# First attention of a fused kernel: the top-32 mask applied to transposed exponentials, scores and exponentials one tile further ahead, row maxima and mask factors moved to the end

## The chip, the cores and the metric

The kernel runs on one core of one Trainium2 chip. The metric is the device time of one execution, in microseconds (us). The engines of the core are TensorE (PE; its weight loads are listed as PEld), VectorE (DVE), ScalarE (ACT), GpSimd (POOL) and SyncE (SP), and each works through its own queue in order. They meet at semaphores.

## The reference, cut to what matters

Two layers of gated attention and feed-forward on x of shape 2 x 1024 x 256. The change is in the first attention, which has 8 heads of width 32 and 64 keys, and keeps of each row of probabilities those whose `attention_weight` is among the 32 largest:

```
scores = einsum('bhqd,bhkd->bhqk', qh, kh)
probs  = softmax(scores, axis=-1)
rank   = argsort(argsort(-attention_weight, axis=-1), axis=-1)
probs  = probs * (rank < TOP_K)                       # TOP_K = 32
probs  = probs / (sum(probs, -1, keepdims=True) + 1e-5)
out    = einsum('bhqk,bhkd->bhqd', probs, vh)
out    = layernorm(out) * gamma + beta
```

The first feed-forward then quantises its input by one scale, the largest |x| of the whole tensor, so nothing of it can begin before the last row of the first attention is done.

## The kernel before, in words

The 2048 rows are 16 tiles (NT = 16) of 128 rows. The program is written out by hand for each engine: a loop over `it` issues, in a fixed order, the steps of several tiles at once (a step of tile `it+1` beside one of tile `it-1`). That written order and the semaphores are all that sets the order of the work.

For one tile t of the first attention:

- DVE finds a value between the 32nd and 33rd largest weight of each head: `halve` (pairwise larger and smaller halves, two `TENSOR_TENSOR`s, L1412 and L1413), `best` (MAX8, L1424) and `drop` (MATCH_REPLACE8, L1430) in two rounds, `cut_pairs` (L1437) and `cut_least` (L1443). POOL subtracts it from the weights (`exceed`, L551, tile `over`). PE transposes `over` (L752), ACT takes the sign and the relu of it (L1171, L1172, tile `signsT`), and PE counts, by matmuls with the constant matrix `count_m`, how many keys rank ahead of each key (`count`, bank 4).
- ACT normalises the rows (`norm0`, L1109), PE transposes them (L733), ACT copies them to `xT` (`evac_x`, L1135), PE multiplies by the keys (scores, L710 `bank<-K,xT`), DVE takes the row maxima (`score_max`, L1457) and ACT the exponentials `e0` with their sums (L1180, 8 activations).
- DVE compares the count with 32 and multiplies the exponentials (`keep`, L1452, tile `p0`). PE transposes `p0` (L781), ACT copies the result (`p0T`, L1165), PE multiplies by the values (L710 `bank<-V,EPB`), DVE divides (`kept_sum`, `kept_inverse`, `output`) and takes the statistics (`output_stats`, `output_moments`). POOL makes the inverse deviation (`rstd`, three small operations), ACT normalises (`o_t`), POOL multiplies by gamma and adds (L568, L570), DVE takes the statistics of the sum (`x1_stats`, `x1_moments`), POOL `rstd` again, ACT writes the normalised rows `XN`, and DVE takes the largest |XN| of the tile (`x1_absmax`, L1501).

After the loop DVE reduces the 16 maxima (L1630), PE spreads the result and the feed-forward starts. The loop also carries side work: transposes of weights on PE and their copies on ACT, rounding of weights on ACT (`it` 4 to 6), key matrices on POOL, the mask factors of the second attention on DVE (`mask_factor`, L1533 to L1536) and the transposed mask (L868, L1215).

Of the kernel before, what the change touches and what calls it, by code (L numbers as in the profile page):

```python
# [26 lines left out]
def flamingo_kernel(nc, x, ctx_in, fside, mask, g_xattn, g_ffn, gamma0, beta0, clip_x, clip_down, w_gate, w_up,  # L27
# [51 lines left out]
    with ExitStack() as stack:  # L79
# [61 lines left out]
        ssum = sb("ssum", [P, 2, H0])  # L141
# [59 lines left out]
        key_i = R[0:1, 9504:10016].bitcast(I32)  # L201
        key_row = R[0:1, 10016:10272].bitcast(BF16)
        one_row = R[0:1, 10272:10336].bitcast(BF16)
# [7 lines left out]
        p0 = PB[:, :, 0:512]  # L211
# [72 lines left out]
        p0_tr = sem("p0_tr")  # L284
        p0T_ready = sem("p0T_ready")
# [187 lines left out]
        def _(pool):  # L473
# [25 lines left out]
            def keys0(b):  # L499
                for c in range(DC):  # L500
# [16 lines left out]
            nc.gpsimd.memset(one_row, 1.0)  # L517
            link(nc.gpsimd.iota(key_i.rearrange("p (h k) -> p h k", h=H0), pattern=[[0, H0], [1, S2]], base=0,
                                channel_multiplier=0))
            nc.gpsimd.tensor_copy(key_row, key_i)  # L520
# [16 lines left out]
            rstd(0, 2, 3, 1e-5, rs0_ready)  # L537
            pool.wait_ge(ld_ctxd, 16 * 4)
# [17 lines left out]
            for it in range(NT + 4):  # L556
# [8 lines left out]
                if 0 <= t < NT - 1:  # L565
# [66 lines left out]
                t = it + 3  # L632
# [3 lines left out]
                if 0 <= t < NT:  # L636
                    rstd(2, t, t + 1, 1e-5, rs1_ready)
                if it + 1 < NT:
                    exceed(it + 1)
                t = it - 1  # L640
                if 0 <= t < NT:
                    rstd(1, t, t + 1, 1e-5, rso_ready)
            for q, k in enumerate(GU):
# [64 lines left out]
        def _(pe):  # L708
# [15 lines left out]
            def queries0(t):  # L724

                u, b = t % 2, t // TB
# [3 lines left out]
                if t >= 2:  # L730
                    pe.wait_ge(signsT_ready, t - 1)
                for c in range(DC):
                    last = nc.tensor.transpose(PS[6][:, c * P:(c + 1) * P], xn_t[:, u, c * P:(c + 1) * P], ident[:])  # L733
                last.then_inc(x_tr, 1)
                pe.wait_ge(xT_ready, t + 1)
                if t % TB == 0:
                    pe.wait_ge(k0_ready, b + 1)
                if t >= 2:
                    pe.wait_ge(exp0, t - 1)
                    pe.wait_ge(nmax0, t - 1)  # L740
                for c in range(DC):
                    last = matmul(PS[u][:, c * HC0 * S2:(c + 1) * HC0 * S2], xT[:, u, c], K0[:, b, c])
                last.then_inc(scores0, 1)

            def over_transpose(t):

                pe.wait_ge(over_ready, t + 1)
                pe.wait_ge(xT_ready, min(t + 2, NT))
                if t == NT - 1:
# [5 lines left out]
            def count(t):  # L755
# [5 lines left out]
                matmul(PS[4][:], one_row, key_row, start=True, stop=False)  # L761
                pe.wait_ge(signsT_ready, t + 1)
                for j in range(KP0):
                    for g in range(2):
                        last = matmul(PS[4][:, j * P:(j + 1) * P], signsT[:, t % 2, g, j * P:(j + 1) * P], count_m[:, g],
                                      start=False, stop=(j == KP0 - 1 and g == 1))
                last.then_inc(counted, 1)

            queries0(0)
            ffn_bank = PS[5][:].bitcast(BF16)  # L770
            for it in range(NT + 1):
                if it + 1 < NT:
                    queries0(it + 1)
                t = it - 1
                if 0 <= t:
                    u, b = t % 2, t // TB
                    pe.wait_ge(p0_ready, t + 1)
                    if t >= 1:
                        pe.wait_ge(p0T_ready, t)
                    for j in range(KP0):  # L780
                        last = nc.tensor.transpose(PS[2][:, j * P:(j + 1) * P], p0[:, u, j * P:(j + 1) * P], ident[:])  # L781
# [1170 lines left out]
```

## Time and profile before

| | |
|---|---|
| median of 3 runs | 579.56 us (577.45 to 581.29) |
| the profiled execution | 580.11 us, of which the span of the trace is 578.0 us |
| busy in the span | PE 446.4, DVE 441.9, ACT 347.1, POOL 335.7 us |
| mean granted TensorE clock | 0.813 |

Read it as follows. The busy times are averages over stages that have different limits, so none of them says what the first attention costs. That stage fills the first 192 us of the span. The trace is read stage by stage below.

### The profile page before, as it was taken

To read this page: it belongs to the slowest core of one execution; us is meant where nothing else is said; L and a number is where in the kernel's file an instruction comes from. 1 tells how busy PE (TensorE), PEld (TensorE's weight loads), DVE (VectorE), ACT (ScalarE), POOL (GpSimd) and SP (SyncE) were. 2 spreads that over 40 slices of the span, in tenths; PEclk is the share of its full clock that TensorE was granted. 3 is DMA by queue.
4 is the path that set the end of the run, shared out by engine and by line. 5 is a ranking of instruction groups with operands and counts; after the bars stand their busy time and mean duration, and the time that the engine had idled before them with its cause. 6 is when DMAs were issued, how large, how long until landed. Compare 5 with 4: busy or idle time off the path is not lost.

```text
span 578.0 us, 11713 instructions
## 1 busy us (share of the span) xinstructions
PE 446.4 (77%) x3070; PEld 352.2 (61%) x3073; DVE 441.9 (76%) x2041; ACT 347.1 (60%) x927; POOL 335.7 (58%) x574
## 2 busy tenths in 40 slices
PE   3657695787785788679997987629999999999900
PEld 2445474565564333357886866514999999999900
DVE  6999999999993479867999999870356565666626
ACT  3564897676666598715776654221677777777600
POOL 7467767867865143554331455474377777777630
PEclk9985577555565799977999899657999999999965
DMA  9950200100000000009920000001122222222139
GB/s 240 260 113 19 60 20 21 36 19 19 2 1 2 0 1 1 1 16 359 381 93 20 21 20 21 19 12 28 39 69 73 74 75 73 74 66 71 55 121 346
DMA packets 49807, 42.51 MB, mean 74 GB/s; under 512 B 29288, under 2 KB 43280, under 8 KB 49360
## 3 DMA queue, kind: packets, MB, share of 16 engines
q1 hardware_dynamic: 44256, 29.40, 17.3%
q0 software_dynamic: 4768, 10.28, 5.7%
q10 hardware_dynamic: 720, 2.10, 0.9%
q8 instruction: 26, 0.43, 0.3%
q14 instruction: 37, 0.30, 0.2%
HBM read 32.07 MB, written 9.70 MB: 72 GB/s over the span
## 4 chain that ended last, share of the span: by engine, by line
DVE 59%; PE 12%; issue 9%; POOL 8%; ACT 5%; DVEq 3%; DMA 3%; SPq 0%; POOLq 0%; ACTq 0%
PE bank L710 11%; DVE R L1424 7%; DVE EPB L1430 6%; DVE oT L1827 5%; POOL rsx L695 4%; DVE wT L1902 3%; DVE nmax L1707 3%; DVE o_t L1891 3%; DVE st L1915 2%; DVEq L1889 2%; DVE EPB L1710 2%; DVE tmp L1910 2%; DMA WR<-result 2%; POOL rsx L694 2%; DVE EPB L1413 1%
## 5 line engine op out<-in xcount | busy, mean ns | idle before, releaser
L710 PEld LDWEIGHTS bank<-xT,EPB 128*128 128x128 f32 x624 | 75.6, 192 | 3.5 <-issue 1.6
L710 PE MATMUL bank<-xT,EPB 128*128 128x128 f32 x624 | 76.1, 275 | 1.1 <-ACT xT L1358 1.1
L710 PE MATMUL bank<-R,K 128*128 x312 | 73.6, 379 | 0.0
L485 POOL TENSOR_SCALAR rs<-mv 128x1 f32<-128x1 f32 (+1 forms) x68 | 16.3, 239 | 78.4 <-DVE mv L1385 32.7
L710 PEld LDWEIGHTS bank<-R,K 128*128 128x128 f32 x312 | 56.3, 190 | 6.1
L1902 DVE SCALAR_TENSOR_TENSOR wT<-tmp,mvx,R 128x256 f32<-128x256 f32 x39 | 19.7, 504 | 43.5 <-POOL rsx L695 43.5
L1424 DVE MAX8 R<-EPB 128x8 f32<-128x32 f32 x512 | 52.4, 175 | 0.1
L703 POOL DMA_INDIRECT wT<-tokens,tab x39 | 41.4, 1062 | 15.5 <-DMA tab<-slot_table 8.1
L688 POOL DMA_INDIRECT result<-wT,tab x39 | 40.0, 1025 | 12.1 <-issue 10.6
L710 PE MATMUL bank<-K,xT 128*128 128x256 f32 x64 | 31.3, 640 | 20.3 <-ACT xT L1135 20.3
L1355 ACT ACTIVATE EPB<-WR 128x1024 f32 x39 | 42.1, 1078 | 6.3 <-DVE tile_r L1879 6.1
L1346 ACT ACTIVATE K<-bank,b1T 128x128 f32<-128x128 f32 x156 | 44.3, 372 | 1.1 <-PE bank L710 1.1
L486 POOL TENSOR_TENSOR rs<-rs,minus_half 128x1 f32<-128x1 f32 (+1 forms) x68 | 41.6, 611 | 5.7
L710 PE MATMUL bank<-V,EPB 128*128 128x66 f32 x128 | 28.5, 395 | 19.2 <-ACT EPB L1165 19.2
L1358 ACT ACTIVATE xT<-bank 128x256 f32<-128x256 f32 x39 | 15.0, 384 | 47.1 <-PE bank L1068 47.1
L1430 DVE MATCH_REPLACE8 EPB<-R,EPB 128x32 f32<-128x32 f32 x256 | 41.7, 175 | 0.0
L710 PEld LDWEIGHTS bank<-V,EPB 128*128 128x128 f32 x128 | 25.7, 298 | 24.6 <-ACT EPB L1165 24.6
L1180 ACT ACTIVATE EPB<-bank,nmax 128x64 f32<-128x64 f32 x128 | 38.1, 322 | 3.9 <-DVE nmax L1457 3.9
L1109 ACT ACTIVATE XN<-X,nb,rs 128x256 f32<-128x256 f32 x32 | 19.0, 595 | 30.8 <-POOL nb L488 30.8
L672 POOL DMA_INDIRECT slot_table<-pair,slot x32 | 31.5, 983 | 9.5 <-issue 8.9
L710 PEld LDWEIGHTS bank<-K,xT 128*128 128x128 f32 x64 | 17.8, 306 | 28.9 <-ACT xT L1135 26.3
L710 PE MATMUL bank<-ones_b,ident_b 128*128 128x512 bf16 x87 | 24.7, 449 | 11.2 <-DVE tile_r L1879 5.7
(270 smaller groups left out, 1280.8 us busy)
## 6 DMA issues: line engine op xcount, KB each, us to landing
WR<-in_fside_Bx8xSxS_dram SPq DMA_DIRECT2D x16, 256.0 KB, 3.2
WR<-in_L_ffn_w_dram SPq DMA_DIRECT2D x2, 2048.0 KB, 12.1
R<-in_L_ffn_w_dram SPq DMA_DIRECT2D x2, 2048.0 KB, 21.4
X<-in_x_dram SPq DMA_DIRECT2D x4, 512.0 KB, 5.5
tokens<-XN SPq DMA_DIRECT2D x16, 128.0 KB
WR<-result SPq DMA_DIRECT2D x3, 512.0 KB, 7.1
WR<-result ACTq DMA_DIRECT2D x3, 512.0 KB, 7.5
out_dram<-X SPq DMA_DIRECT2D x3, 512.0 KB, 6.3
```

The lines of the kernel that those rows point to most:

```text
L486: link(nc.gpsimd.tensor_tensor(r, r, minus_half[:, 0:t1 - t0], ALU.pow))
L672: nc.gpsimd.indirect_dma_start(out=table[:, :], out_offset=bass.IndirectOffsetOnAxis(ap=slot[:, k, t:t + 1], axis=0), in_=pair[:, k, t], i ...
L688: nc.gpsimd.indirect_dma_start(out=y_d[:, :], out_offset=result(k), in_=y_t[:, k % NY], in_offset=None).then_inc(y_stored[k % NY], 16)
L703: nc.gpsimd.indirect_dma_start(out=xt[:, k % NXT], out_offset=None, in_=xn_d[:, :], in_offset=token(k)).then_inc(ld_xt[k % NXT], 16)
L710: return nc.tensor.matmul(out, lhsT, rhs, start=start, stop=stop)
L1180: last = nc.scalar.activation(e0[:, u, h * S2:(h + 1) * S2], PS[u][:, h * S2:(h + 1) * S2], ACT.Exp, bias=nmax[:, u, h:h + 1], accum_out=s ...
L1346: last = nc.scalar.activation(hT[:, k % 2, c * P:(c + 1) * P], PS[1 + k % 2][:, c * P:(c + 1) * P], ACT.Gelu, bias=b1T[:, bass.ds(e, 1), c])
L1355: nc.scalar.activation(w1c[:, k % 2], w1s[:, bass.ds(e, 1)].rearrange("p a c f -> p (a c) f"), ACT.Copy).then_inc(w1c_ready, 1)
L1424: last = V.max(tops[:, a, h, 8 * r:8 * r + 8], halves[:, t % 2, a, h])
L1430: last = V.match_replace(halves[:, t % 2, a, h], tops[:, a, h, 0:8], halves[:, t % 2, a, h], LOWEST)
L1827: link(V.reciprocal(out, PS[6][:, D:2 * D]))
L1902: link(V.scalar_tensor_tensor(y_t[:, j % NY], tmp[:, v], mvx[:, v, 0:1], flat(lgs[:, bass.ds(e, 1)]), ALU.subtract, ALU.mult))
```

## The change

- **Count.** The one-row matmul that put each key's index into the bank, and the eight small matmuls behind it, become two matmuls with `count_m` as weights and `signsT` (512 columns) as the moving operand. The count comes out transposed (keys on partitions). The index of the key is now in the limit it is compared with: `limit`, one value for each partition, 32 minus the key's number.
- **Mask.** PE transposes the exponentials `e0` themselves (L765 in the new file), ACT copies them to `e0T`, and `keep` writes `p0T` directly. Nothing stands between `keep` and the product with the values. The number of transposes and copies is the same; they are done before the mask, not behind it.
- **Further ahead.** In iteration `it`, PE makes the scores of tile `it+2` (before: `it+1`), DVE the row maxima and ACT the exponentials of `it+1` (before: `it`). The sums `ssum` get four buffers. A fourth tile's statistics, the first two tiles' scores and tile 0's exponentials are done ahead of the loop.
- **Order on DVE.** `score_max` stands ahead of `norm0_stats`, `halve` late in the iteration, `output_moments` at its end. `x1_absmax` and `mask_factor` leave the loop. All maxima come after it, as groups of 4, 4, 6, 1 and 1 tiles. `exceed` of the last tile and the multiplication by gamma and sum of the last two (before: the last one) are done by DVE.
- **The end on PE and ACT.** The mask transposes come one iteration earlier (13 and 14).

PE in one tile period of the loop (the one that also transposes the last part of the down weights); `xn_t` are normalised rows, `EPB` holds p0 (before) or e0 (after), `R` the signs and the count matrix. Before:

```order
L733 MATMUL bank<-ident,xn_t 128x128 x2
L710 MATMUL bank<-K,xT 128x256 x2
L781 MATMUL bank<-ident,EPB 128x128 x4
L752 MATMUL bank<-ident,R 128x128 x4
L710 MATMUL bank<-V,EPB 128x66 x4
L710 MATMUL bank<-R 128x512
L710 MATMUL bank<-R 128x128 x8
L843 MATMUL bank<-ident_b,R 128x128 x4
```

PE in the same place now:

```order
L735 MATMUL bank<-ident,xn_t 128x128 x2
L745 MATMUL bank<-ident,R 128x128 x4
L713 MATMUL bank<-V,EPB 128x66 x4
L713 MATMUL bank<-K,xT 128x256 x2
L713 MATMUL bank<-R 128x512 x2
L765 MATMUL bank<-ident,EPB 128x128 x4
L856 MATMUL bank<-ident_b,R 128x128 x4
```

The transposes of `over` and the product with the values moved ahead of the scores, the transposes of the exponentials went behind the count, and nine matmuls of the count became two.

ACT at the start of the stage, from the copy of tile 1's transposed rows. Before:

```order
L1135 ACTIVATE xT<-bank 128x256
L1109 ACTIVATE xn_t<-X,nb,rs 128x256
L1124 ACTIVATE EPB<-EPB 128x256
L1171 ACTIVATE R<-bank 128x512
L1172 ACTIVATE R<-R 128x512
L1180 ACTIVATE EPB,ssum<-bank,nmax 128x64 x8
```

ACT in the same place now:

```order
L1148 ACTIVATE xT<-bank 128x256
L1122 ACTIVATE xn_t<-X,nb,rs 128x256
L1160 ACTIVATE EPB,ssum<-bank,nmax 128x64 x8
L1168 ACTIVATE EPB<-bank 128x512
L1148 ACTIVATE xT<-bank 128x256
L1193 ACTIVATE R<-bank 128x512
L1194 ACTIVATE R<-R 128x512
L1122 ACTIVATE xn_t<-X,nb,rs 128x256
L1160 ACTIVATE EPB,ssum<-bank,nmax 128x64 x8
L1137 ACTIVATE EPB<-EPB 128x256
```

The negation that `best` of tile 2 needs (L1124, now L1137) stood behind two copies, and stands behind two sets of exponentials, the copy of the transposed ones and the signs.

DVE from the last `cut_least` on. Before:

```order
L1443 TENSOR_REDUCE R<-R 128x8
L1480 TENSOR_TENSOR o_t<-bank,rden 128x256
L1501 TENSOR_REDUCE amax<-XN 128x1
L1485 BN_STATS st<-o_t 128x6
L1489 BN_AGGR mv<-st 128x2
L1452 SCALAR_TENSOR_TENSOR EPB<-bank,EPB 128x512
L1457 TENSOR_REDUCE nmax<-bank 128x8
L1493 BN_STATS st<-X 128x6
```

DVE in the same place now:

```order
L1471 TENSOR_REDUCE R<-R 128x8
L1479 TENSOR_TENSOR R<-WR,R 128x512
L1490 SCALAR_TENSOR_TENSOR EPB<-bank,R,EPB 128x512
L1538 TENSOR_REDUCE amax<-XN 128x4
L1504 SCALAR_TENSOR_TENSOR den<-ssum,bank 128x8
L1570 TENSOR_REDUCE vfac<-mask_b 128x16
L1510 RECIPROCAL rden<-den 128x8
L1571 TENSOR_SCALAR vfac<-vfac 128x16
L1517 TENSOR_TENSOR o_t<-bank,rden 128x256
L1490 SCALAR_TENSOR_TENSOR EPB<-bank,R,EPB 128x512
```

The output of tile 13 and the maxima of tile 15's scores moved ahead of this point; the subtraction for tile 15, the maxima of |XN| and the mask factors moved behind it.

The diff, cut to its core:

```diff
 @@ PE
+            def count(t):
+                ...
+                for g in range(2):
+                    last = matmul(PS[4][:], count_m[:, g], signsT[:, t % 2, g], start=(g == 0), stop=(g == 1))
+            def exp_transpose(t):
+                pe.wait_ge(exp0, t + 1)
+                if t >= 1:
+                    pe.wait_ge(e0T_ready, t)
+                for j in range(KP0):
+                    last = nc.tensor.transpose(PS[2][:, j * P:(j + 1) * P], e0[:, t % 2, j * P:(j + 1) * P], ident[:])
+            for t in range(2):
+                x_transpose(t)
+                scores_of(t)
+            exp_transpose(0)
             for it in range(NT + 1):
+                if it + 2 < NT:
+                    x_transpose(it + 2)
                 if it < NT:
                     over_transpose(it)
+                if 0 <= it - 1:
+                    values0(it - 1)
+                if it + 2 < NT:
+                    scores_of(it + 2)
                 if it < NT:
                     count(it)
+                if it + 1 < NT:
+                    exp_transpose(it + 1)
 @@ ACT
+                if it + 3 < NT:
+                    act.wait_ge(rs0_ready, it + 4)
+                    norm0(it + 3)
+                if it + 1 < NT:
+                    exponentials0(it + 1)
+                if it + 2 < NT:
+                    negate(it + 2)
+                if it + 1 < NT:
+                    evac_exp(it + 1)
 @@ DVE
             def keep(t):
                 dve.wait_ge(counted, t + 1)
-                dve.wait_ge(exp0, t + 1)
+                dve.wait_ge(e0T_ready, t + 1)
                 if t >= 2:
-                    dve.wait_ge(p0_tr, t - 1)
-                V.scalar_tensor_tensor(p0[:, u], PS[4][:], float(TOP), e0[:, u], ALU.is_lt,
-                                       ALU.mult).then_inc(p0_ready, 1)
+                    dve.wait_ge(pv0, t - 1)
+                V.scalar_tensor_tensor(p0T[:, u], PS[4][:], limit[:, 0:1], e0T[:, u], ALU.is_lt, ALU.mult).then_inc(p0_ready, 1)
-                if 4 <= it:
-                    last = x1_absmax(it - 4)
+            exceed_last(NT - 1)
+            keep(NT - 2)
+            x1_absmax(0, 4)
+            kept_sum(NT - 2)
+            mask_factor(0)
+            ...
+            x1_absmax(NT - 2, NT - 1)
+            x1_moments(NT - 1)
+            last = x1_absmax(NT - 1, NT)
```

## Rows read from the trace of the kernel before

**Rows 1.** Page, 40 slices: granted TensorE clock, tenths of full speed.
```profile
PEclk9985577555565799977999899657999999999965
```
**Rows 2.** Windows: stretch, length, busy time (instructions) of each engine, clock, DMA share, GB/s.
```profile
132.00:146.00 14.00, 11.58 (x50) 8.97 (x50) 14.00 (x111) 8.96 (x28) 10.62 (x21) 0.50 0.09 20
174.00:188.00 14.00, 7.87 (x47) 6.00 (x45) 5.10 (x17) 9.69 (x29) 8.08 (x18) 0.50 0.00 1
```
**Rows 3.** Groups of DVE instructions, 30 to 160 us: busy us, mean ns, idle before.
```profile
L1413 DVE TENSOR_TENSOR EPB<-WR 128x256 f32<-128x256 f32 x12 | 8.1, 671 | 0.0
L1501 DVE TENSOR_REDUCE amax<-XN 128x1 f32<-128x256 f32 x9 | 3.7, 408 | 0.0
```
**Rows 4.** Chain of work that ended last, DVE steps: start us, length us, what.
```profile
76.93 0.33 DVE amax L1501
...
111.17 1.12 DVE vfac L1533
112.29 0.59 DVE EPB L1452
...
127.13 0.59 DVE nmax L1457
...
137.74 0.59 DVE nmax L1457
```
**Rows 5.** Timeline of POOL and DVE where `halve` runs: start us, us, engine, line.
```profile
145.54 0.81 POOL L570 TENSOR_TENSOR X<-X,o_t 128x256 f32<-128x256 f32 x1
...
145.68 0.95 DVE L1413 TENSOR_TENSOR EPB<-WR 128x256 f32<-128x256 f32 x1
...
114.42 0.42 DVE L1413 TENSOR_TENSOR EPB<-WR 128x256 f32<-128x256 f32 x1
```
**Rows 6.** Timeline of PE over one tile period.
```profile
108.70 0.63 PE L733 MATMUL bank<-ident,xn_t 128*128 128x128 f32 x2
...
110.08 2.07 PE L710 MATMUL bank<-K,xT 128*128 128x256 f32 x4 [0.75 <-ACT xT L1135]
...
112.94 1.12 PE L781 MATMUL bank<-ident,EPB 128*128 128x128 f32 x4 [0.78 <-DVE EPB L1452]
...
113.85 1.06 PE L752 MATMUL bank<-ident,R 128*128 128x128 f32 x4
...
115.83 1.97 PE L710 MATMUL bank<-V,EPB 128*128 128x66 f32 x8 [0.92 <-ACT EPB L1165]
...
117.73 1.57 PE L710 MATMUL bank<-R 1*128 1x512 bf16 x9
...
119.09 0.85 PE L834 MATMUL bank<-ident_b,R 128*128 128x128 bf16 x6
```
**Rows 7.** Chain of work that ended last, ACT near the end of the stage.
```profile
176.23 2.46 ACT EPB L1180 x16
178.69 0.91 ACT mask_i L1215
...
181.12 0.49 ACT o_t L1109
```
**Rows 8.** Timeline just behind the stage: two forms near to the new ones.
```profile
190.09 3.15 PE L710 MATMUL bank<-ones_b,ident_b 128*128 128x512 bf16 x7 [5.47 <-DVE mv L1497]
...
199.52 0.75 DVE L1655 SCALAR_TENSOR_TENSOR R<-bank,sxgu,EPB 128x512 f32<-128x512 f32 x1 [3.05 <-ACT EPB L1261]
```
**Rows 9.** Chain and timeline of DVE and ACT at marks of the stage.
```profile
13.51 0.49 DVE L1437 SCALAR_TENSOR_TENSOR R<-R 128x128 f32<-128x128 f32 x1
...
170.18 0.29 DVE L1443 TENSOR_REDUCE R<-R 128x8 f32<-128x128 f32 x1
...
186.20 0.19 DVE mv L1489
...
187.75 0.61 ACT o_t L1109
...
192.40 0.17 DVE L1630 TENSOR_REDUCE sc<-amax 128x1 f32<-128x16 f32 x1
```

More of the change, by code:

```diff
@@ L516, in _ @@
             nc.gpsimd.memset(ident_b[:], 0.0)
[L517 to L520, printed above, removed]
+            for half in range(2):
+                link(nc.gpsimd.iota(key_i[half * S2:(half + 1) * S2], pattern=[[0, 1]], base=TOP, channel_multiplier=-1))
+            nc.gpsimd.tensor_copy(limit, key_i)
             link(nc.gpsimd.memset(count_m, 0.0))
@@ L555, in _ @@
             exceed(0)
-            for it in range(NT + 4):
+            for it in range(NT + 2):
                 t = it - 1
@@ L642, in _ @@
                     rstd(1, t, t + 1, 1e-5, rso_ready)
+                if it == NT - 1:
+                    rstd(2, NT - 3, NT - 2, 1e-5, rs1_ready)
+            for t in range(NT - 2, NT):
+                rstd(2, t, t + 1, 1e-5, rs1_ready)
             for q, k in enumerate(GU):
@@ new lines, in scores_of @@
+            def scores_of(t):
+                u, b = t % 2, t // TB
+                pe.wait_ge(xT_ready, t + 1)
+                if t % TB == 0:
+                    pe.wait_ge(k0_ready, b + 1)
+                if t >= 2:
+                    pe.wait_ge(exp0, t - 1)
+                for c in range(DC):
+                    last = matmul(PS[u][:, c * HC0 * S2:(c + 1) * HC0 * S2], xT[:, u, c], K0[:, b, c])
+                last.then_inc(scores0, 1)
+            for t in range(2):
+                x_transpose(t)
+                scores_of(t)
@@ L770, in _ @@
+            exp_transpose(0)
             ffn_bank = PS[5][:].bitcast(BF16)
             for it in range(NT + 1):
[L772 to L781, printed above, removed]
-                    last.then_inc(p0_tr, 1)
+                if it + 2 < NT:
+                    x_transpose(it + 2)
@@ L1141, in _ @@
             negate(1)
+            evac_x(1)
+            act.wait_ge(rs0_ready, 3)
+            norm0(2)
+            exponentials0(0)
+            evac_exp(0)
             bank = PS[5][:].bitcast(BF16)
-            for it in range(NT + 4):
-                if it + 1 < NT:
-                    evac_x(it + 1)
+            for it in range(NT + 2):
+                if it + 2 < NT:
+                    evac_x(it + 2)
                 t = it - 2
@@ L1548, in _ @@
             best(0, 0, 0)
-            for t in range(3):
+            for t in range(4):
                 norm0_stats(t)
@@ L1610, in _ @@
[L1610 to L1612 removed]
+                if 0 <= it - 1:
                     output(it - 1)
[L1614 to L1616 removed]
+                best(it + 1, 1, 1)
+                if 0 <= it - 1:
                     output_stats(it - 1)
+                cut_pairs(it + 1)
+                if 0 <= it - 1:
+                    output_moments(it - 1)
@@ L1618, in _ @@
+                cut_least(it + 1)
                 if it == 6:
@@ L1627, in _ @@
                                             ALU.add).then_inc(v1_ready, 1)
+            exceed_last(NT - 1)
[3 more added lines that the diff above has]
+            mask_factor(0)
+            kept_inverse(NT - 2)
+            mask_factor(1)
+            output(NT - 2)
+            keep(NT - 1)
+            output_stats(NT - 2)
+            mask_factor(2)
+            output_moments(NT - 2)
+            x1_stats(NT - 3)
+            mask_factor(3)
+            x1_moments(NT - 3)
+            kept_sum(NT - 1)
+            x1_absmax(4, 8)
+            kept_inverse(NT - 1)
+            add_late_output(NT - 2)
+            output(NT - 1)
+            x1_stats(NT - 2)
+            output_stats(NT - 1)
+            x1_moments(NT - 2)
+            output_moments(NT - 1)
+            x1_absmax(8, NT - 2)
+            add_late_output(NT - 1)
+            x1_stats(NT - 1)
+            link(x1_absmax(NT - 2, NT - 1))
+            x1_moments(NT - 1)
+            last = x1_absmax(NT - 1, NT)
             link(last)
```

233 lines of the change are left out of this document (103 added, 130 removed).

## Prediction, made before the changed kernel ran

> **What bounds the kernel now.** The reader should look first at where the stage ends and which engine is never idle in it. The stage that the change touches ends when DVE reduces the 16 maxima, at 192.4 us [rows 9]. Behind it the program is the same, so the change is worth what it moves that point by. The windows show two regimes. In the loop DVE is busy 14.00 of 14 us while PE has 11.6 and ACT 9.0 [rows 2]: DVE's own work sets the pace, and what is taken from DVE there comes off the time, but only as long as the others can follow. Behind the last `cut_least` (170.2 us [rows 9]) DVE is busy 5.10 of 14 us [rows 2]: there a chain that runs through all engines sets the pace, and DVE's work is free where it fits into its waits. I call 170.5, the end of that `cut_least`, T0, and take the sum in two pieces, up to T0 and from T0. For DVE steps I use the step lengths of the chain, not busy times, as neighbouring instructions overlap: the reduction of |XN| is busy 0.41 us, but moves the next start by 0.33 [rows 3, 4].
>
> **Up to T0.**
>
> - *Maxima of |XN|.* Ten of the 16 stand ahead of T0 (iterations 4 to 13): 10 x 0.33 = -3.3 us [rows 4]. No one waits for them there.
> - *Mask factors.* The first takes 1.12 us on the path [rows 4]; the three small ones behind it I put at 0.2 together. -1.3 us.
> - *`halve` held up by POOL.* The second instruction of `halve` took 0.42 us in one place and 0.95 us in another, there beside POOL's sum of the same size [rows 5]. Over 12 tiles it was busy 8.1 us [rows 3], against 12 x 0.42 = 5.0 undisturbed: 3.1 us lost. POOL's two 128x256 operations of a tile (gamma, sum) follow ACT's `o_t`, which follows the end of the DVE iteration. I lay them out at 3.0 to 4.5 us into the new iteration. `halve` moves from about 3.5 us into it to about 7.2, when POOL has only its 128x1 operations to do. -3.0 us; bounds 0 (held there too) and -3.1.
> - *`keep` with a limit in memory.* The old form takes 0.59 on the path [rows 4] and compares with a constant. The same shape with one value for each partition took 0.75 busy [rows 8]; I estimate +0.08 each, 14 of them ahead of T0: +1.1 us (bounds 0 and +2.2).
> - *Work that crosses T0.* `score_max` of tile 15 (0.59 [rows 4]) and `output`, its statistics and moments of tile 13 (about 0.75) now stand ahead of T0: +1.3 us. It isn't new work, the tail starts with less.
> - *A new wait at the start.* `best` of tile 2 needs its negation on ACT. That now stands behind a long row: `score_max(0)` can end at 15.0 us (`cut_pairs` at 13.5 [rows 9], 0.5 for the fourth tile's statistics, 0.9 for itself), then exponentials 2.46 [rows 7], transposes of them 1.1 [rows 6], copy 0.6, copy of tile 2's rows 0.4, transposes of `over` 1.1 [rows 6], signs 1.2, `norm0` 0.5, exponentials 2.4, negation 0.4: 25.1 us. DVE has work until 23.7 (15.1 + an iteration of 7.9 without `keep` + the first `best` 0.75). It waits 1.4 us; `kept_sum(0)` waits perhaps 0.3 more, since the transposes of `over(1)` stand behind tile 3's copy. +1.7 us (bounds 0.5 and 4).
> - *Can PE and ACT keep up?* The DVE period in the loop is now some 10.6 us (successive `score_max` at 127.1 and 137.7 [rows 4]). It becomes about 10.6 - 0.33 - 0.5 + 0.1 = 9.8. PE at the low clock (0.50 in the first of the windows [rows 2]) goes round in this ring: transposes of `over` 1.06, values 1.97, scores 2.07, count, transposes of exponentials 1.12, a weight transpose 0.85, transposes of rows 0.63 [rows 6] and ACT's copy 0.4. The count was 1.57 for nine matmuls; two of 512 columns are 2 x 0.44 = 0.9, by seven of them in 3.15 us [rows 8]. Sum 9.0, below 9.8. ACT's ring (copy, `over`, signs, `norm0`, exponentials, their transposes, copy, `XN`) adds to 7.7, plus up to 0.8 of side work. Both fit. Iteration 5 has 4 us of rounding and copies on ACT and two sets of matmuls on PE, and may overrun: +0.3 us net (bounds 0 and 2).
>
> Sum up to T0: -3.3 - 1.3 - 3.0 + 1.1 + 1.3 + 1.7 + 0.3 = -3.2, so T0 falls at 167.3 us.
>
> **From T0.** Before, 192.4 - 170.5 = 21.9 us. The new chain, in us behind T0. ACT enters it with a backlog: in iteration 14 it starts exponentials(15) at -4.8 (`score_max(15)` ends 4.0 us into that iteration of 8.8), 2.46, transposes 1.1, copy and `XN` 1.1, `b1T` 0.2, the mask transposes 1.1 on PE, their copy 0.9, the table load with its first use 1.5 (179.6 to 181.1 [rows 7]), `o_t(13)` 0.5, then the signs of tile 15, done at +5.4. Count 0.9: +6.3. DVE has used this time for `exceed_last`, `keep(14)`, four maxima, a mask factor and `output(14)`, done at +6.25. `keep(15)` +7.0, values 1.97 [rows 6] +9.0, four maxima meanwhile, the late sum of tile 14, `output(15)` and moments: +12.5. From moments to the normalised `o_t` 2.0 us (186.4 to 188.4 [rows 9]), hidden in part by six maxima: +14.4. Gamma, sum, statistics, one maximum, moments: +16.2. POOL and ACT again 1.9, the last maximum 0.4: +18.5. That is -3.4 us. What went out of the chain are the transposes 1.1 and the copy 0.5 between mask and values, the exponentials of tile 15 (2.46 [rows 7]), which stood between its signs and its `keep`, and POOL's late `exceed`. What came in is the backlog. Bounds: -5.5 (TensorE at its full clock, no backlog) and 0.
>
> **Sum.** -3.2 - 3.4 = -6.6 us. The profiled execution took 580.1, which gives 573.5; the median of before is 0.5 below it, so I predict **573.0 us**.
>
> **A rule that speaks against the `halve` term.** The row shows a two-input DVE instruction at 0.95 us beside a POOL operation of 0.81 [rows 5]. The Trainium skill, "SBUF — State Buffer", section "Who interferes with whom", says that a DVE instruction with two SBUF inputs contends with any GpSimd instruction that reads SBUF, the loser being blocked for the whole instruction. By that rule the move would not free `halve`, since POOL's 128x1 operations read SBUF too, and the term would be between 0 and -3; the trace agrees with the blocking, but shows no `halve` beside a 128x1 operation.
>
> **The rivals.**
>
> - *`halve` is held up all the same, or another pair collides.* POOL's `rstd` of the row statistics falls exactly where `halve` now stands. For it: DVE and POOL are both busy over 10 of 14 us [rows 2]. Against it: those operations are small. The 3.0 us stay lost: 576.0.
> - *The tail gains nothing.* The backlog on ACT (mask copy and table load ahead of the last signs) moves by 3 us or more what the removed transposes save. For it: some 3.7 us of such work (0.9 and 1.5 of it in [rows 7], the rest transposes) are ahead of the signs. 576.4.
> - *Slower: PE becomes the bound.* The new order joins `over`, values, scores, count and the transposes of exponentials into one ring that must go round once in a period, and there is 0.8 us of room at the low clock. It decides at 10.6 us a period: hops between engines that I have not counted would have to add 1.6 us to the ring of 9.0. If it comes to 11.2, twelve periods cost 12 x 1.4 = 16.8 us over my 9.8, so 590; at 10.9, 586. Against it: PE now waits 2.4 of 14 us in these windows [rows 2], and loses 0.7 us of count.
> - *The start is worse.* Exponentials two tiles deep ahead of the first negation, and one wait more in iteration 1 and 5: 3 to 5 us instead of 2.0. 577.
> - *TensorE gets its full clock.* The granted clock is 0.5 through the loop but nearly 1.0 in slices behind it [rows 1], and tighter PE work may raise it. Then values and transposes in the tail shorten by some 2.5 us: 570.
>
> **How the numbers follow.** Forecast 0.45; halve held up 0.13; tail without gain 0.13; PE the bound 0.08; start worse 0.09; full clock 0.12. Of the forecast's share about three quarters lie below 573.8, which is faster by over 1% (about what a measurement of this kernel can tell from no change); with the full clock that is 0.46. Within 1% 0.45, slower 0.09. The range reaches from the full clock (569) to the end of the start case (579) and leaves out PE as the bound and two terms failing together.
>
> **What would show it.** Right: DVE still 14.00 of 14 busy in the loop, `score_max` 9.8 us apart, the second `halve` instruction at 0.42 us everywhere, one wait of 1 to 2 us of the third or fourth `best` group near 24 us, T0 near 167, the last reduction near 186. Wrong: DVE idle before `keep` or `kept_sum` in the loop with PE as releaser (PE bound), `halve` at over 0.6 us, `cut` to last maximum over 21 us. What would upset it all is a granted clock that differs behind the stage, where nothing is changed.

## The result, and the profile after

The changed kernel takes 572.91 us in the median (7 runs, 572.06 to 575.13) against 579.04 before (7 runs, 577.38 to 581.29). The ratio is 0.9903, with a 95% interval of 0.9878 to 0.9929: a gain of 1.0%, clear of the noise. The forecast was 573.0. The profiled execution took 572.06 us, of which the span is 570.1 (before 580.11 and 578.0).

The page's clock row, which answers to [rows 1]: in the slices of the loop (the fourth to the twelfth) most digits are 6 or 7 now, where most were 5.

```profile
PEclk9985676676655999789998998658999999999965
```

The two windows of [rows 2]:

```profile
132.00:146.00 14.00, 10.93 (x46) 7.54 (x46) 14.00 (x118) 11.29 (x45) 11.56 (x21) 0.62 0.06 13
174.00:188.00 14.00, 5.88 (x21) 3.42 (x22) 8.82 (x27) 3.00 (x5) 6.25 (x16) 0.54 0.00 1
```

In the loop DVE is still busy 14.00 of 14 us, but has 118 instructions in it instead of 111: the same time holds more work. In the second window its share rose (8.82 us against 5.10), in part by the moved maxima, and it still waits. That window lies later in the new stage, whose marks are 4.5 to 6 us earlier.

The groups of DVE between 30 and 160 us, for [rows 3] and [rows 5] (L1440 and L1441 are the two instructions of `halve`, L1490 is `keep`):

```profile
L1490 DVE SCALAR_TENSOR_TENSOR EPB<-bank,R,EPB 128x512 f32<-128x512 f32 x13 | 9.5, 734 | 0.0
L1441 DVE TENSOR_TENSOR EPB<-WR 128x256 f32<-128x256 f32 x13 | 5.4, 418 | 0.0
L1440 DVE TENSOR_TENSOR EPB<-WR 128x256 f32<-128x256 f32 x13 | 5.3, 407 | 0.0
```

The second instruction of `halve` takes 0.418 us in the mean, where it took 0.671: it is no longer held. (I call an instruction held when part of its busy time is a wait for POOL's instruction to end. The first one is held once, 0.59 us in iteration 6, beside a POOL operation of 128x768.)

The start, timeline of DVE: the new wait.

```profile
24.95 0.85 DVE L1452 MAX8 R<-EPB 128x8 f32<-128x32 f32 x8 [1.41 <-ACT EPB L1137]
```

The end of the stage, timeline of DVE, PE and ACT from the last `cut_least` (L1471) to the reduction of the 16 maxima (L1682); it answers to [rows 7] and [rows 9].

```profile
165.63 0.29 DVE L1471 TENSOR_REDUCE R<-R 128x8 f32<-128x128 f32 x1
...
166.42 1.06 PE L881 MATMUL bank<-ident_b,mask_b 128*64 128x128 bf16 x16 [1.11 <-ACT b1T L1243]
167.53 1.02 ACT L1246 ACTIVATE mask_i<-bank 128x1024 bf16<-128x1024 bf16 x1 [1.25 <-PE bank L881]
168.57 1.28 ACT L1126 ACT_TABLE_LOAD   x1
...
171.07 0.63 ACT L1194 ACTIVATE R<-R 128x512 bf16<-128x512 bf16 x1
...
171.84 1.01 PE L713 MATMUL bank<-R 128*128 128x512 bf16 x2 [1.70 <-ACT R L1194]
172.89 0.75 DVE L1490 SCALAR_TENSOR_TENSOR EPB<-bank,R,EPB 128x512 f32<-128x512 f32 x1 [0.38 <-PE bank L713]
...
174.04 0.15 DVE L1526 BATCH_NORM_AGGREGATE mv<-st 128x2 f32<-128x6 f32 x1
174.34 1.94 PE L713 MATMUL bank<-V,EPB 128*128 128x66 f32 x8 [1.49 <-DVE mv L1526]
176.32 0.16 DVE L1504 SCALAR_TENSOR_TENSOR den<-ssum,bank 128x8 f32<-128x8 f32 x1 [1.59 <-PE bank L713]
...
181.68 0.43 DVE L1557 TENSOR_TENSOR o_t<-o_t,gam 128x256 f32<-128x256 f32 x1 [0.36 <-ACT o_t L1122]
...
183.28 0.42 DVE L1538 TENSOR_REDUCE amax<-XN 128x1 f32<-128x256 f32 x1 [0.26 <-ACT XN L1122]
183.74 0.18 DVE L1534 BATCH_NORM_AGGREGATE mv<-st 128x2 f32<-128x6 f32 x1
...
185.92 0.42 DVE L1538 TENSOR_REDUCE amax<-XN 128x1 f32<-128x256 f32 x1 [2.00 <-ACT XN L1122]
186.37 0.17 DVE L1682 TENSOR_REDUCE sc<-amax 128x1 f32<-128x16 f32 x1
```

The last `cut_least` starts at 165.63 (before 170.18), the last reduction at 186.37 (before 192.40). So 6.0 of the 7.9 us by which the spans differ arise in the stage: 4.55 up to the last `cut_least` and 1.5 behind it. The other 1.9 lie behind the stage, where nothing was changed. They aren't explained; the seven runs of one kernel lie 3 to 4 us apart.

### The profile page after: what moved, and what is told of

The parts are those of the page before. It is cut to its first block, busy times and chain, and to the rows that moved or that the text cites. A ratio compares the mean times of both kernels' runs of the same rounds, so it can differ in the third digit from the quotient of the medians.

```text
span 570.1 us, 11497 instructions
## 1 busy us (share of the span) xinstructions
PE 430.8 (76%) x2961; PEld 335.5 (59%) x2961; DVE 440.4 (77%) x2033; ACT 346.0 (61%) x927; POOL 330.8 (58%) x571
## 4 chain that ended last, share of the span: by engine, by line
DVE 57%; PE 11%; issue 10%; POOL 9%; ACT 5%; DVEq 3%; DMA 3%; POOLq 0%; SPq 0%; ACTq 0%
PE bank L713 9%; DVE R L1452 7%; DVE EPB L1458 6%; DVE oT L1879 5%; POOL rsx L698 4%; DVE wT L1954 3%; DVE nmax L1759 3%; DVE o_t L1943 3%; DVE st L1967 2%; DVEq L1941 2%; DVE EPB L1762 2%; DMA WR<-result 2%; POOL rsx L697 2%; DVE tmp L1962 2%; DVE EPB L1490 2%
## 5 line engine op out<-in xcount | busy, mean ns | idle before, releaser
L485 POOL TENSOR_TENSOR rs<-rs,minus_half 128x1 f32<-128x1 f32 (+1 forms) x68 | 41.6, 612 | 5.7
L745 PE MATMUL bank<-ident,R 128*128 128x128 f32 x64 | 14.9, 376 | 33.4 <-POOL R L550 19.3
L713 PE MATMUL bank<-ones_b,ident_b 128*128 128x512 bf16 x87 | 23.5, 433 | 13.5 <-DVE mv L1534 7.8
L745 PEld LDWEIGHTS bank<-ident,R 128*128 128x128 f32 x64 | 9.6, 187 | 37.2 <-POOL R L550 22.6
```

The costliest lines, as they stand in the source:

```text
L485: link(nc.gpsimd.tensor_tensor(r, r, minus_half[:, 0:t1 - t0], ALU.pow))
L713: return nc.tensor.matmul(out, lhsT, rhs, start=start, stop=stop)
```

## The experiments

Twelve kernels ran. Those with one execution have a time that tells little, so they are read by marks of their trace: the starts of the first and the last `cut_least` and of the last reduction. The first mark alone differs by up to 1.0 us between kernels whose programs are the same up to there (14.46 to 15.44), which is the margin of a single mark. The stretch from the last `cut_least` to the last reduction repeats far better: 22.20 to 22.22 us in the five kernels with the old structure, 20.69 to 20.76 in the five with the new structure and its unchanged end.

| kernel | first | last `cut_least` | last reduction | time |
|---|---|---|---|---|
| before | 14.03 | 170.18 | 192.40 | 579.04 (7 runs) |
| b_halve | 13.54 | 167.40 | 189.60 | 577.9 (1) |
| b_maxima | 13.32 | 169.89 | 192.10 | 579.6 (1) |
| b_order | 13.35 | 165.25 | 187.45 | 574.41 (4) |
| b_nogamma | 13.30 | 172.14 | 194.34 | 581.6 (1) |
| after | 14.58 | 165.63 | 186.37 | 572.91 (7) |
| a_halve | 15.44 | 172.45 | 193.19 | 581.2 (1) |
| a_maxloop | 14.55 | 170.07 | 190.07 | 576.0 (1) |
| a_count2 | 14.48 | 165.69 | 186.38 | 574.2 (1) |
| a_const | 14.49 | 164.94 | 185.70 | 573.3 (1) |
| a_mom | 14.46 | 165.53 | 185.91 | 572.0 (1) |
| a_start | 15.36 | 165.95 | 186.71 | 572.1 (1) |
| a_tail | 14.54 | 165.15 | 183.02 | 571.70 (4) |
| a_both | 14.67 | 164.58 | 182.46 | 569.96 (6) |

**b_order: only the order of DVE.** The kernel before, with `halve` late in the iteration and the maxima and mask factors behind the loop.

```diff
-                if it + 2 < NT:
-                    halve(it + 2)
 ...
                     x1_stats(it - 2)
+                if it + 2 < NT:
+                    halve(it + 2)
 ...
-                if 9 <= it <= 12:
-                    mask_factor(it - 9)
-                if 4 <= it:
+                if NT <= it:
```

> The kernel before, with only the order on VectorE changed: halve late in the iteration (its negation on ScalarE behind the exponentials), maxima of |XN| and mask factors behind the loop. Mask, count, transposes and the depth of scores and exponentials stay as before. Theory (the order on VectorE carries the gain in the loop): 10 x 0.33 + 1.3 + 3.0 = 7.6 us less up to the last cut_least (near 163 us instead of 170.5), the rest behind it 22 us as before, so 571 to 572 us, as fast as the changed kernel or faster. Rival (the order only pays with scores and exponentials a tile ahead): VectorE waits for the negation or for transposed probabilities, last cut_least at 167 or later, 575 us or more.

Measured: ratio to before 0.9894 (0.9862 to 0.9925), the last `cut_least` at 165.25, which is 4.9 us less where I expected 7.6. The median is 2.4 to 3.4 us above the time expected. It gives the whole gain of the changed kernel within the intervals. Everything else in the change together (the mask on transposed exponentials, the extra tile ahead, the new end) is worth 1.1 us at the last reduction, which the times can't tell from nothing: behind the last `cut_least` the changed kernel is 1.5 us shorter (20.74 against 22.20), ahead of it 0.4 longer. The moved maxima cost nothing in the old end, which stays at 22.2 us. One wait of 1.5 us on a DMA of the feed-forward's inputs stands here (1.0 in b_halve); the changed kernel has none.

**b_halve and b_maxima: the two halves of it.**

> The kernel before with one edit: halve of DVE late in the iteration, and its negation on ACT behind the exponentials; maxima and mask factors stay in the loop. Together with the moved maxima this brought the last cut_least from 170.2 to 165.3 us. My theory: the halves collide with POOL's 128x256 operations only in their old place, and what they lose there (3.1 us by busy time) comes off: last cut_least at 167 to 167.5, halve at 0.42 us everywhere, span near 575. Rival (the two moves help each other; DVE's other work now falls beside POOL's): less than 1.5 us, cut_least at 169 or later, some other two-input instruction longer than before.

> The kernel before with the other edit alone: all maxima of |XN| and the mask factors behind the loop, halve where it was. My terms: 10 x 0.33 + 1.3 = 4.6 us off the last cut_least, so 165.6, and the tail longer by up to 1 us. Rival, from the kernel after with halve put back (its last cut_least at 172.5): with halve in its old place the work that is taken out is given back, since the halves then fall more squarely beside POOL's operations: cut_least at 168 or later, the two halves at over 0.6 us in the mean.

Measured: `halve` alone brings the last `cut_least` 2.8 us forward (2.3 counted from the first mark), as the term of 3.0 says. The maxima and factors alone bring 0.3 us (nothing, counted from the first mark), where my sum has 4.6. Together they bring 4.9, so the two aren't independent.

Two things take the gain of b_maxima back. One is a single wait. In iteration 6, where PE and ACT also work on weights, `kept_sum` waits 1.44 us for PE, and that period takes 11.22 us against 9.90 in the kernel before, which has no wait there:

```profile
86.86 0.16 DVE L1467 SCALAR_TENSOR_TENSOR den<-ssum,bank 128x8 f32<-128x8 f32 x1 [1.44 <-PE bank L710]
```

The other is in every late period of the loop: with the maxima moved out, `cut_least` still comes at 130.06 and 140.63, 10.57 us apart, against 10.61 before. The timeline of b_maxima in that period, POOL and DVE:

```profile
134.16 0.73 POOL L568 TENSOR_TENSOR o_t<-o_t,gam 128x256 f32<-128x256 f32 x1
134.49 0.68 DVE L1412 TENSOR_TENSOR EPB<-WR 128x256 f32<-128x256 f32 x1
134.97 0.78 POOL L570 TENSOR_TENSOR X<-X,o_t 128x256 f32<-128x256 f32 x1
135.10 0.94 DVE L1413 TENSOR_TENSOR EPB<-WR 128x256 f32<-128x256 f32 x1
```

`halve` arrives 0.22 us earlier than it did (134.71 in the same period before) and runs into POOL's multiplication by gamma as well. Each of the two instructions ends 0.28 us behind the end of POOL's (134.89 and 135.17; 135.75 and 136.04). What was saved ahead of `halve` is spent inside it: between 30 and 160 us its two instructions are busy 14.9 us, against 13.3 in the kernel before. A busy DVE hides a wait on POOL. The wait in iteration 6 and these 1.6 us are most of what is missing; about 1 us of it isn't explained.

**a_halve: the changed kernel with `halve` back in its old place.**

> The changed kernel with halve back behind the first drop, where GpSimd multiplies by gamma and sums. Theory (halve was held up by GpSimd): the second instruction of halve has a mean of 0.6 us or more again, and the last cut_least comes up to 3 us later than 165.9 us. Rival (its lost time came from elsewhere): 0.42 us and 165.9 us.

Measured: the last `cut_least` at 172.45, the last reduction at 193.19, later than in the kernel before. Up to the last `cut_least` that is 6.8 us more than in the changed kernel, 6.0 counted from the first mark, and twice the term. The reason is the one above, with everything ahead of `halve` shorter: both instructions are held (groups between 60 and 155 us: 0.622 and 0.711 us in the mean). The timeline:

```profile
125.48 0.72 POOL L567 TENSOR_TENSOR o_t<-o_t,gam 128x256 f32<-128x256 f32 x1
125.66 0.82 DVE L1440 TENSOR_TENSOR EPB<-WR 128x256 f32<-128x256 f32 x1
126.28 0.80 POOL L569 TENSOR_TENSOR X<-X,o_t 128x256 f32<-128x256 f32 x1
126.41 0.95 DVE L1441 TENSOR_TENSOR EPB<-WR 128x256 f32<-128x256 f32 x1
```

Again both end 0.28 us behind POOL. So up to the last `cut_least` the other parts are worth nothing as long as `halve` stands there. The end keeps its gain (20.74 us behind the last `cut_least`, as in the changed kernel).

**a_maxloop: the changed kernel with the maxima and mask factors in the loop again.**

> The changed kernel with the maxima of tiles 0 to 10 and the mask factors back in the loop, behind output. In the kernel before, moving them out alone gave 0.3 us, since halve waited beside POOL; here halve is clear of POOL. Theory: their price is real here, 11 x 0.33 + 1.3 = 4.9 us at most, at least the 2.1 us that they gave on top of the moved halve in the old structure: last cut_least at 168 to 170.5, last reduction 1 us less late than that, since the tail has less to do. Rival: in the new structure other engines now set the period and hide them: cut_least within 0.7 us of 165.6.

Measured: the last `cut_least` at 170.07, 4.4 us later, the last reduction 3.7 later. Here the instructions cost nearly what I counted by their steps (4.9), since `halve` keeps its 0.42 us. The same work, ten or eleven maxima and the factors, is worth 0.3 us beside a held `halve` and 4.4 beside a free one. The wait for PE in iteration 6 has a part in both: it isn't there in a_maxloop, and is 0.71 us in the changed kernel.

**b_nogamma: less work on POOL.**

```diff
-                    link(nc.gpsimd.tensor_tensor(o_t[:, t % 2], o_t[:, t % 2], gam[:], ALU.mult))
```

> The kernel before without POOL's multiplication by gamma in the loop (leaves gamma out of the first 15 tiles). DVE's program is untouched. With the maxima alone moved out, the last cut_least came only 0.3 us earlier, and the second instruction of halve still ended 0.28 us behind POOL's sum. Theory: in the old order DVE cannot pass that point before POOL's sum has ended, so POOL's pair sets the period and DVE's 14.00 busy of 14 hides the wait. Then 0.73 us less of POOL in each tile brings 0.4 to 0.5 us a period: last cut_least at 164 to 166, the second halve instruction near 0.42 us. Rival: DVE's own work sets the period and the hold is a fixed cost wherever POOL has a large operation: cut_least within 1 us of 170.2.

My theory predicted 4 to 6 us less, and the kernel is 2.0 us later. The hold is real, but what comes behind it on POOL was left out. The timeline (lines stand one lower in this file: L1412 is the second instruction of `halve`):

```profile
135.15 0.73 POOL L569 TENSOR_TENSOR X<-X,o_t 128x256 f32<-128x256 f32 x1
135.73 0.42 DVE L1411 TENSOR_TENSOR EPB<-WR 128x256 f32<-128x256 f32 x1
135.84 1.23 POOL L621 TENSOR_TENSOR K<-k1T,sel 128x512 f32<-128x512 f32 x1
136.08 1.26 DVE L1412 TENSOR_TENSOR EPB<-WR 128x256 f32<-128x256 f32 x1
```

POOL's next instruction, the key matrix of 1.23 us, has moved forward and now catches `halve`, which ends 0.27 us behind it. In earlier periods an operation of 128x768 does the same. Between 30 and 160 us the two instructions of `halve` are busy 15.0 us instead of 13.3, which is 1.7 of the 2.0 us. It is the start of POOL's instruction relative to DVE's that prices it. The rival that the hold is a fixed cost has fallen too: 1.26 us here, 0.94 before.

**a_count2: is PE near its limit?** The count is issued twice.

```diff
-                for g in range(2):
+                for g in (0, 1, 0, 1):
```

> The changed kernel with the two matmuls of the count issued twice (same result), about 0.9 us more TensorE work for each tile at the low clock. Theory of the prediction (ring of 9.0 us against a period of 9.7): the ring becomes 9.9, so the period grows by about 0.2 us, 2 to 3 us at the last cut_least. Rival (TensorE has more room than I added up, since it is at the full clock part of the time): nothing moves by more than 0.5 us up to the last cut_least, and about 0.9 us behind it.

Measured: the timeline of PE has the count at 1.91 us (four matmuls, 1.01 for two) in a period, and all marks stay within 0.1 us. PE waits in each period for POOL's `over`; the wait shrinks from 2.55 us in the changed kernel to 1.91 in a_count2:

```profile
130.29 1.12 PE L745 MATMUL bank<-ident,R 128*128 128x128 f32 x4 [2.55 <-POOL R L550]
...
130.36 0.66 PE L745 MATMUL bank<-ident,R 128*128 128x128 f32 x4 [1.91 <-POOL R L550]
```

The test is weaker than meant, since the granted clock rose with the added work, from 0.68 to 0.74 between 60 and 165 us, and PE was busy only 1.2 us longer there. The one wait of DVE for PE in the loop, in iteration 6, grew from 0.7 to 1.3 us. In the end `keep` of tile 15 starts at 172.90 instead of 172.89, since the doubled count took 1.38 us in place of 1.01 but began 0.36 earlier. PE as the bound of the period is out at the clock that these kernels were granted; how it is at 0.50 throughout, no run shows.

**a_const: the price of the limit in memory.** `keep` compares with a constant (leaves out the key's index in the comparison, so another mask is applied).

```diff
-                V.scalar_tensor_tensor(p0T[:, u], PS[4][:], limit[:, 0:1], e0T[:, u], ALU.is_lt, ALU.mult)
+                V.scalar_tensor_tensor(p0T[:, u], PS[4][:], 0.0, e0T[:, u], ALU.is_lt, ALU.mult)
```

> The changed kernel with keep comparing with the constant 0.0 instead of the limit of each partition (leaves out the index of the key in the comparison, so the mask is another one). It prices the operand: my term was 0.08 us each, 1.1 us up to the last cut_least. By the traces (0.73 against 0.67 busy, steps 0.65 against 0.59) I expect keep at 0.67 us in the mean and the last cut_least 0.8 to 1.0 us earlier, 164.7. Rival: the difference is the wait on another bank's or buffer's reader, or the form of the product's operands, and keep stays at 0.73.

Measured: `keep` takes 0.675 us in the mean instead of 0.734, and the last `cut_least` comes 0.7 us earlier (164.94). The operand costs 0.06 us each.

**a_start: the wait at the start.** The negation of tile 2 ahead of the exponentials of tile 1, the small work of iteration 0 one iteration later.

```diff
+                if it == 0:
+                    negate(it + 2)
                 if it + 1 < NT:
                     exponentials0(it + 1)
-                if it + 2 < NT:
+                if 0 < it and it + 2 < NT:
                     negate(it + 2)
```

> The changed kernel with one edit at its start: the negation of tile 2 ahead of the exponentials of tile 1, and the small work of iteration 0 on ACT (clips, gate) one iteration later. It tells what the new wait at the start costs. My theory: the wait of 1.41 us of the third MAX8 group goes, and all later marks come 1.4 us earlier (last cut_least 164.5, last reduction 185.0). Rival: the exponentials of tile 1, now 0.3 us later, and what stands behind them make kept_sum(0) or keep(0) wait instead, and 0.5 us or less is left of it.

Measured: the wait of 1.41 us is gone, but `kept_sum(0)` now waits:

```profile
30.66 0.16 DVE L1506 SCALAR_TENSOR_TENSOR den<-ssum,bank 128x8 f32<-128x8 f32 x1 [0.65 <-PE bank L713]
```

From the first `cut_least` to the third it is 18.06 us against 18.74 (0.7 gained), to the last 150.59 against 151.05 (0.5). The first of the two stretches repeats within 0.02 us in four kernels whose start is that of the changed one (18.74 to 18.76). The rival was right: half of a wait at the head of a chain is handed on.

**a_mom and a_tail: the end.** a_mom moves only the moments of tile 14 ahead of `keep` of tile 15. a_tail also moves the second mask transposes, their copy and the table load behind the last signs, and the factors and maxima into the waits.

```diff
 PE, ACT
-                if 13 <= it <= 14:
+                if it in (13, 15):
 ...
+                if it == NT - 1:
+                    fetch(ACT.Silu, 0)
 DVE
-            keep(NT - 1)
             output_stats(NT - 2)
-            mask_factor(2)
             output_moments(NT - 2)
             ...
+            keep(NT - 1)
```

> The changed kernel with one edit in its end: the statistics, a mask factor and the moments of tile 14 ahead of keep of tile 15. The product with the values of tile 15 waited until 174.34, since its bank is only free with those moments, though its input was there at 173.64. Theory: DVE has 0.38 us of waiting ahead of that keep, so the moments fit in part; values(15) starts 0.5 us earlier and the last reduction comes at 185.9. Rival: keep(15) is late by as much, and it stays at 186.4; then the 3.4 us of the reordered end are all of the mask transposes and the table load.

> The changed kernel with its end reordered: the second mask transposes and their copy, and the fetch of the Silu table, behind the signs of the last tile; a mask factor ahead of the first late kept_sum; output_moments of tile 14 ahead of keep of tile 15. Theory (ScalarE's backlog and the wait of the last product with the values for output_moments of tile 14 are what the tail lost against the forecast): keep(15) ends about 2 us earlier, the last reduction 3.5 to 5 us earlier than 186.4 us, about 569 us. Rival (the chain of the last two tiles through GpSimd is the bound in any case): 1 us or less.

Measured: a_mom brings the last reduction to 185.91, 0.5 us less, of which 0.1 stood at the last `cut_least` already. a_tail brings it to 183.02, 3.4 us less and just under the 3.5 to 5 expected, and the ratio to 0.9847 (0.9811 to 0.9883). The timeline of ACT, PE and DVE in a_tail:

```profile
168.10 0.63 ACT L1194 ACTIVATE R<-R 128x512 bf16<-128x512 bf16 x1
168.75 1.28 ACT L1126 ACT_TABLE_LOAD   x1
...
169.82 1.06 PE L881 MATMUL bank<-ident_b,mask_b 128*64 128x128 bf16 x16
...
170.81 0.75 DVE L1490 SCALAR_TENSOR_TENSOR EPB<-bank,R,EPB 128x512 f32<-128x512 f32 x1
```

The signs of tile 15 are done at 168.7 instead of 171.7, and `keep` of tile 15 starts at 170.81 instead of 172.89, now without a wait. 0.5 us of each arose ahead of the last `cut_least` (165.15 instead of 165.63), where the two programs are the same up to iteration 13 and most of it stands in iteration 6. So the backlog on ACT was worth 2.5 us at the signs and 1.6 at `keep`. The other 1.3 us of the stretch (17.87 us instead of 20.74) lie behind `keep`, where DVE's work is reordered; only the moments of tile 14 were tried alone.

**a_both: a version that beats both kernels.** a_tail and a_start together.

> The changed kernel with the reordered end (which brought the last reduction from 186.4 to 183.0) and the edit at the start together. If the two add: last cut_least at 164, last reduction at 182, median near 570.5, ratio to before 0.983. If the gain at the start is taken back by a later wait: 183.0 and 571.7, ratio 0.985.

Measured: 569.96 us (6 runs, 565.86 to 571.18), ratio to before 0.9801 (0.9758 to 0.9844); the interval lies below that of the changed kernel (0.9878 to 0.9929). The last reduction starts at 182.46, 3.9 us before that of the changed kernel. The two edits add: the stretch from the first to the third `cut_least` is that of a_start (18.04 us), the one behind the last `cut_least` that of a_tail (17.88).

## Why the prediction held, step by step

The total was right (573.0 forecast, 572.91 measured), because two errors cancel: the loop gained more than I said and the end less.

**What bounds it.** Half right. DVE sets the pace of the loop, but I read its 14.00 busy of 14 us [rows 2] as its own work. In six of the 12 tiles between 30 and 160 us, the last four among them, 0.4 to 0.5 us of the period was a wait on POOL inside `halve` [rows 5]. I had the row, and took it as a term; I didn't see that such a wait also takes back what is saved ahead of it.

**Up to T0: forecast -3.2 us, measured -4.55.**

- *`halve`, -3.0:* right in size where I costed it. b_halve gave 2.8, and the group fell from 0.671 to 0.418 us.
- *Maxima and factors, -3.3 and -1.3:* right only because `halve` moved as well. Alone 0.3 us (b_maxima, with the wait for PE in iteration 6), with `halve` free 4.4 (a_maxloop). The sum of independent terms was the wrong form. It came out near, since the change contains both.
- *`keep`, +1.1:* too much. 0.06 us each, 0.7 up to T0 (a_const).
- *The start, +1.7:* the wait of `best` was forecast at 1.4 and measured 1.41. The wait of 0.3 at `kept_sum(0)` didn't come, but comes as 0.65 once the first is gone (a_start).
- *Iteration 5, +0.3:* it came in iteration 6, with one wait of 0.7 us on PE (`kept_sum`) and one of 0.2 on POOL, and that period takes 10.95 us against 9.90 before.
- *The size as a whole:* the first `cut_least` is 0.55 us later than before, and the fifth 2.1 later (54.38 to 56.52), of which the start wait is 1.4. From there to the last it is 109.1 us instead of 115.8, so -6.7. My terms for the loop add to -6.2 and the crossing work, which also falls behind the fifth mark, to +1.3, together -4.9. So the stretch behind the fifth mark gave 1.8 us more than I said, 0.4 of it by `keep`, and the stretch ahead of it cost 0.4 more (2.1 against 1.7), which is within the margin of a mark. Whether the rest is the loop or crossing work that I took too high, no run tells.
- *PE and ACT keep up:* right but for the wait in iteration 6, by the windows and, as far as it reaches, by a_count2. The period forecast at 9.8 us is 9.71 where weights are transposed beside it (119.11, 128.82, 138.53) and 9.25 behind that.

**From T0 (165.9 us in the changed kernel): forecast -3.4 us, measured -1.5.** This step failed in part, at three places of the chain. The signs were done at +5.8 behind T0 (forecast +5.4) and `keep` of tile 15 at +7.7 (+7.0), since the count began late and ran 1.01 us. Then the product with the values waited for something my chain doesn't have: its bank has one buffer, free only with `output_moments` of tile 14. It started at 174.34, when `keep` had been done for 0.7 us. That is the overlooked step. a_mom starts the product 0.5 us earlier (173.84) and shortens the stretch behind the last `cut_least` by 0.4 us (20.38 instead of 20.74). `kept_sum` of tile 15 came at +10.4 (I had +9.1), the moments at +13.75 (12.5). The last 0.7 us are behind them: the forecast had +18.5, measured is +20.45. Most of it is the maximum of tile 14, which waits for ACT between the statistics and the moments of tile 15: the statistics were done at 183.03, the moments start at 183.74. The backlog on ACT was in my sum with its parts, and a_tail shows what it is worth, 2.5 us at the signs. Another cost was in my sum too, but I called such work free: from the last `kept_sum` to the end of the moments of tile 15 it is 3.4 us (176.32 to 179.68), against 1.7 in the kernel before (184.65 to 186.38) and 2.6 in a_tail. Four maxima and the late sum of tile 14 stand in that chain.

**The rivals.** A held `halve` didn't happen in its new place, though POOL's 128x1 operations run beside it, as this timeline from the start of the changed kernel shows:

```profile
20.32 0.57 POOL L485 TENSOR_TENSOR rs<-rs,minus_half 128x1 f32<-128x1 f32 x1
20.57 0.41 DVE L1440 TENSOR_TENSOR EPB<-WR 128x256 f32<-128x256 f32 x1
```

L1440 begins with 0.32 us of L485 to go, and takes its usual 0.41 us. Beside a larger operation it would have ended 0.27 us behind POOL, at 21.16. No `halve` of the 14 in the changed loop was held by a 128x1 operation. I wrote that the trace of before shows no `halve` beside such an operation. It does:

```profile
9.81 1.23 POOL L486 TENSOR_TENSOR rs<-rs,minus_half 128x1 f32<-128x1 f32 x1
9.86 0.41 DVE L1412 TENSOR_TENSOR EPB<-WR 128x256 f32<-128x256 f32 x1
```

Here it is POOL that takes longer (1.23 us, 0.59 in the mean). This row would have spoken for the -3.0. The Trainium skill, "SBUF — State Buffer", section "Who interferes with whom", says that such a pair contends and that the loser waits for the whole instruction. For POOL's 128x256 and 128x512 operations the traces agree that one of the two waits, mostly `halve` (0.68 to 1.26 us instead of 0.42); at the 128x1 operation of 20.32 neither does, and there the measurement decides. The end without gain was half true: it gave 1.5 of 3.4. PE as the bound happened only in iteration 6 (0.71 us). The start cost 2.1 us, not 3 to 5; that rival's own sum is off, since 3 to 5 us instead of 2.0 give 574 to 576, not 577. The granted clock rose, from 0.64 to 0.71 over the first 192 us, and in the end only from 0.50 to 0.54 (the two windows from 174 to 188 us). Since DVE sets the pace of the loop, I expect that it bought little there; no run isolates it.

## What to carry to other kernels

A two-input DVE instruction whose time varied (0.42 in one place, 0.95 in another) was a wait on POOL here, and a full busy row then hides a ring between two engines. Look where each such instruction ends: if it is at a fixed distance behind POOL's, expect little from work removed ahead of it until it is moved away, and nearly its full length afterwards. Look too whether a POOL instruction beside a DVE one that took its usual time is longer than elsewhere: then POOL paid. Cost edits in pairs there, look for the one iteration in which other engines have no room (iteration 6 here), and ask what POOL does next before you shorten what it does now. In the end of a stage list for every product what frees its bank, not only what feeds it, and keep work that can wait out of the chain.

## What the runs showed of the hardware

- A `TENSOR_TENSOR` with two SBUF inputs of 128x256 takes 0.42 us alone. Begun during a POOL `TENSOR_TENSOR` of 128x256 or 128x512, it ended 0.27 to 0.28 us behind POOL's end in all five rows shown (0.68, 0.94, 0.82, 0.95 and 1.26 us). In those rows POOL lost at most 0.08 (0.80 instead of 0.72). Begun 0.15 us before POOL's end (135.73, in b_nogamma) it lost nothing, and ended 0.27 us behind it as well.
- It isn't always DVE that waits. In the kernel before POOL's sum began 0.12 us into the first `halve` instruction (103.06) and 0.21 us before the second. The second took its 0.42 us, and POOL 1.22 instead of 0.78:

```profile
103.18 1.22 POOL L570 TENSOR_TENSOR X<-X,o_t 128x256 f32<-128x256 f32 x1
103.39 0.42 DVE L1413 TENSOR_TENSOR EPB<-WR 128x256 f32<-128x256 f32 x1
```

  The row of 114.42 [rows 5], which I took for undisturbed, is another: POOL's 128x768 `TENSOR_SCALAR` beside it (114.10) takes 1.43 us, and 0.88 at 125.18. What decides which of the two waits, no run here tells.
- A small DVE `TENSOR_SCALAR` on one SBUF input, 128x16, is held too. It takes 0.17 us in a_count2, where POOL is idle, and 0.68 us in the changed kernel, where it begins during POOL's sum and ends with it:

```profile
171.43 0.72 POOL L569 TENSOR_TENSOR X<-X,o_t 128x256 f32<-128x256 f32 x1
171.50 0.68 DVE L1571 TENSOR_SCALAR vfac<-vfac 128x16 f32<-128x16 f32 x1
```

- POOL's small operations wait too. Its 128x1 `TENSOR_SCALAR` begins while the first `halve` instruction runs, 0.09 us before the second, and takes 0.56 us instead of 0.26 (timeline of the changed kernel):

```profile
30.98 0.37 DVE L1440 TENSOR_TENSOR EPB<-WR 128x256 f32<-128x256 f32 x1
31.18 0.56 POOL L487 TENSOR_SCALAR nb<-mv,rs 128x1 f32<-128x1 f32 x1
31.27 0.42 DVE L1441 TENSOR_TENSOR EPB<-WR 128x256 f32<-128x256 f32 x1
```

- A limit read from memory, one value for each partition, adds 0.06 us to a `SCALAR_TENSOR_TENSOR` of 128x512 with one PSUM input (0.734 against 0.675).
